# An audio tower: coefficients issued in front of the key rows, a narrower transposition, and biases spread once

## What was changed

In the delta stage the transfer of the coefficients of a turn, with its wait for a free buffer, is moved ahead of the wait and the eight key-row transfers of the turn's first chunk. The transposition of the updates takes 128 columns (two pairs of batches, 64 columns each) in place of 160 consecutive ones. In the batch-expert stage two matmuls spread all eight biases over the partitions, ScalarE multiplies them by the gates on their way out of PSUM, the bias matmul of every tile is dropped, and VectorE adds the bias to the rows of h ahead of each batch's products.

```diff
@@ expert_of_batch: TensorE
+                pe.wait_ge(picked, 32 * B)
+                for part in range(2):
+                    mm = nc.tensor.matmul(psum[6 + part][0:TT, 0:D * B // 2], ones[0:1, 0:TT],
+                                          b_sel[:, part * B // 2:(part + 1) * B // 2, :].rearrange("p b d -> p (b d)"),
+                                          start=True, stop=True)
+                mm.then_inc(bias_psum, 1)
                 pe.wait_ge(gated_ready, 1)
...
-                            nc.tensor.matmul(out, ones[0:1, 0:TT], b_sel[:, bass.ds(2 * i + u, 1), :], start=True, stop=False)
                             mm = nc.tensor.matmul(out, xT[:, u, t * TT:(t + 1) * TT], w_sel[:, bass.ds(2 * i + u, 1), :],
-                                                  start=False, stop=True)
+                                                  start=True, stop=True)
@@ expert_of_batch: ScalarE, ahead of its copies of xT
+                act.wait_ge(gates_kept, 1)
+                act.wait_ge(bias_psum, 1)
+                for b in range(B):
+                    part, at = divmod(b, B // 2)
+                    ins = nc.scalar.activation(bias[0:TT, b, :], psum[6 + part][0:TT, at * D:(at + 1) * D], ACT.Identity,
+                                               scale=gates[0:TT, b:b + 1])
+                ins.then_inc(bias_ready, 1)
@@ expert_of_batch: VectorE
-                chain.add(nc.vector.tensor_tensor(w_sel[:], w_sel[:], spread(gates[:], D), ALU.mult))
-                chain.link(nc.vector.tensor_tensor(b_sel[:], b_sel[:], spread(gates[0:1, :], D), ALU.mult))
+                chain.link(nc.vector.tensor_tensor(w_sel[:], w_sel[:], spread(gates[:], D), ALU.mult))
                 dve.sem_inc(gated_ready, 1)
                 dve.sem_inc(y_free, 2)
+                dve.wait_ge(bias_ready, 1)
...
                     for u in range(2):
+                        rows = h[0:TT, bass.ds((2 * i + u) * NT, NT), :]
+                        chain.link(nc.vector.tensor_tensor(rows, rows, bias[0:TT, bass.ds(2 * i + u, 1), :].broadcast_to(
+                            [TT, NT, D]), ALU.add))
                         dve.wait_ge(y_psum, 2 * i + (u + 1))
@@ delta_rule: buffers
-        u_rows = m.sbuf("u_rows", [128, RING, STREAMS, BS // 2, 96])
+        u_rows = m.sbuf("u_rows", [128, RING, STREAMS, BS // 2, 64])
@@ delta_rule: SyncE
                 def body(c, u, first, turn, half, uses, bank, tile):
+                    if u == 0:
+                        sp.wait_ge(coef_free, turn + 1)
+                        sp.dma_start(coef[:, half].rearrange("p b c k -> p b (c k)"),
+                                     coef_dram[:, :, bass.ds(c, RING), :].rearrange("b p c k -> p b (c k)")
+                                     ).then_inc(coef_ready[half], 16)
                     if not isinstance(c, int):
                         sp.wait_ge(s_psum[1], 2 * (c - RING) + 2)
                     for w in range(4):
...
                             sp.dma_start(k_rows[at:at + C, u, :, :], src).then_inc(rows_ready[u], 16)
-                    if u == 0:
-                        sp.wait_ge(coef_free, turn + 1)
-                        sp.dma_start(coef[:, half].rearrange("p b c k -> p b (c k)"),
-                                     coef_dram[:, :, bass.ds(c, RING), :].rearrange("b p c k -> p b (c k)")
-                                     ).then_inc(coef_ready[half], 16)
@@ delta_rule: VectorE
-                        nc.vector.transpose(u_rows[:, u, x].rearrange("p j k -> p (j k)")[:, 0:160],
-                                            u_pad[:, u, b, :].rearrange("p b k -> p (b k)")[:, 0:160]).then_inc(u_ready[x], 1)
+                        nc.vector.transpose(u_rows[:, u, x], u_pad[:, u, b, :].rearrange("p (j a) k -> p j (a k)", a=2)[:, :, 0:64]
+                                            ).then_inc(u_ready[x], 1)
```

More of the change, by code:

```diff
@@ L798, in expert_of_batch @@
         b_sel = m.sbuf("b_sel", [1, B, D])
+        bias = m.sbuf("bias", [128, B, D])
         xT = m.sbuf("xT", [128, 2, L])
@@ L805, in expert_of_batch @@
             m.sem(s) for s in ("gates_ready", "gated_ready", "xT_ready", "xT_free", "y_psum", "y_free"))
+        bias_psum, bias_ready, gates_kept = (m.sem(s) for s in ("bias_psum", "bias_ready", "gates_kept"))
         per_part = [NEXP * SLOTS * ROW // 128 // ZERO_PARTS, B * L * ACTIVE * D // 128 // ZERO_PARTS]
@@ L920, in _ @@
                 chain.link(nc.vector.tensor_copy(gates[:], psum[5][:, 0:B]))
+                dve.sem_inc(gates_kept, 1)
                 dve.wait_ge(picked, 32 * B)
-                chain.add(nc.vector.tensor_tensor(w_sel[:], w_sel[:], spread(gates[:], D), ALU.mult))
-                chain.link(nc.vector.tensor_tensor(b_sel[:], b_sel[:], spread(gates[0:1, :], D), ALU.mult))
+                chain.link(nc.vector.tensor_tensor(w_sel[:], w_sel[:], spread(gates[:], D), ALU.mult))
                 dve.sem_inc(gated_ready, 1)
                 dve.sem_inc(y_free, 2)
+                dve.wait_ge(bias_ready, 1)
                 after = NTILES + chain.n
                 with dve.Fori(0, B // 2) as i:
-                    chain = Chain(dve, dve_chain, after + 2 * (2 + NT) * i)
+                    chain = Chain(dve, dve_chain, after + 2 * (3 + NT) * i)
                     for u in range(2):
+                        rows = h[0:TT, bass.ds((2 * i + u) * NT, NT), :]
+                        chain.link(nc.vector.tensor_tensor(rows, rows, bias[0:TT, bass.ds(2 * i + u, 1), :].broadcast_to(
+                            [TT, NT, D]), ALU.add))
                         dve.wait_ge(y_psum, 2 * i + (u + 1))
@@ L941, in _ @@
                         chain.settle()
-                    assert chain.n == 2 * (2 + NT)
+                    assert chain.n == 2 * (3 + NT)
 C = 10
```

## What the kernel has to compute

```python
def expert_of_batch(x, Wg, bg, We, be):          # x: 8 x 750 x 128
    scores = softmax(mean(x, axis=1) @ Wg + bg)
    idx = argmax(scores, axis=-1)                # one expert for each batch
    gate = take_along_axis(scores, idx[:, None], axis=-1)
    y = einsum('bsd,bdo->bso', x, We[idx]) + be[idx][:, None, :]
    return gate[:, :, None] * y                  # added to h

def step(S, inp):                                # 750 steps, 8 batches x 8 heads
    qt, kt, vt, bt = inp
    pred = einsum('bhk,bhkv->bhv', kt, S)
    S = S + einsum('bhk,bhv->bhkv', kt, bt * (vt - pred))
    return S, einsum('bhk,bhkv->bhv', qt, S)
```

## Where the time went without the edit

| what | value |
|---|---|
| median time of 3 runs | 2024.82 us |
| the profiled execution: its time, its span | 2028.11 us, 2026.3 us |
| busy share of the span: TensorE, VectorE, ScalarE, GpSimd | 72%, 49%, 47%, 21% |
| loop of the batch experts, 724.5 to 793.5 us: TensorE busy, VectorE busy, granted clock | 68.53 us, 17.00 us, 0.50 |
| its VectorE statistics of one batch | 1.36 us |
| multiplication of the fetched weights by the gates (128 x 1024, VectorE) | 1.23 us |
| delta loop, 1065 to 1440 us: TensorE busy, VectorE busy, granted clock | 282.93 us, 282.54 us, 0.50 |
| first and last transposition of the delta loop start at | 1074.6 us, 1435.3 us |
| eight issues of key rows on the SyncE queue | 3.57 us |

### Profiler output for the unedited kernel

One profiled execution on the slowest core, in us unless ns is written; L12 is line 12 of the kernel. 1 busy time (PEld: TensorE's weight loads), 2 busy tenths in 40 slices (PEclk: granted clock), 3 DMA queues, 4 the chain that ended last, 5 costly groups with the idle time before them and its releaser, 6 DMA issues. The chain is left out here.

```text
span 2026.3 us, 56172 instructions
## 1 busy us (share of the span) xinstructions
PE 1458.4 (72%) x18052; PEld 993.6 (49%) x18052; DVE 997.4 (49%) x3215; ACT 943.0 (47%) x2415; POOL 423.6 (21%) x575
## 2 busy tenths in 40 slices
PE   8654599999999377765546778777767761499991
PEld 4333233333443245543324666666555551499991
DVE  1388122222222423666976777878456663133333
ACT  1143488888887200345322444444332220377770
POOL 0033000000000100004541111111114546255551
PEclk9766699999999555897775555555566555699995
DMA  3012423232320600112442223232101111766656
GB/s 72 4 68 91 82 39 46 46 46 46 46 43 2 264 25 7 28 33 100 170 185 65 78 67 82 63 82 63 26 7 29 32 25 36 247 212 206 207 153 190
DMA packets 152214, 167.82 MB, mean 83 GB/s; under 512 B 47855, under 2 KB 128957, under 8 KB 150206
## 3 DMA queue, kind: packets, MB, share of 16 engines
q1 hardware_dynamic: 132390, 133.98, 24.7%
q0 software_dynamic: 13504, 26.54, 4.1%
q10 hardware_dynamic: 6232, 6.14, 1.1%
HBM read 101.67 MB, written 66.53 MB: 83 GB/s over the span
## 5 line engine op out<-in xcount | busy, mean ns | idle before, releaser
L668 ACT ACTIVATE att_e<-tower_banks,att_guard 125x750 f32<-125x750 f32 x384 | 339.2, 885 | 75.8 <-PE tower_banks L565 71.6
L565 PE MATMUL tower_banks<-att_piece_b,att_piece_a 96*125 96x375 bf16 x768 | 202.5, 351 | 26.7 <-DMA att_piece_b<-head_pieces 10.2
L590 PE MATMUL tower_banks<-att_e,att_values 125*32 125x187 f32 (+2 forms) x2816 | 198.1, 355 | 14.9 <-DVEq L733 14.7
L2101 POOL DMA_INDIRECT result_rows<-experts_y,experts_index x128 | 127.8, 999 | 133.0 <-DVE experts_y L2224 110.7
L1638 POOL DMA_INDIRECT slot_rows<-finish_rows,finish_slot_in x96 | 114.5, 1193 | 166.0 <-ACT finish_rows L1852 106.2
L565 PEld LDWEIGHTS tower_banks<-att_piece_b,att_piece_a 96*125 96x125 bf16 x768 | 81.8, 139 | 130.3 <-ACT att_e L668 99.8
L729 DVE COPY att_values<-attention_values_n 125x64 f32 (+1 forms) x96 | 18.7, 195 | 243.8 <-ACT att_e L668 220.1
L1205 POOL TENSOR_TENSOR coef_products<-delta_values_k_all 128x675 f32 (+8 forms) x72 | 77.9, 1098 | 287.8 <-PEq L1213 226.0
L1447 PE MATMUL tower_banks<-delta_u_rows,delta_k_rows 26*32 26x64 f32 x2400 | 98.2, 307 | 55.3 <-issue 27.4
L1472 ACT ACTIVATE delta_coupling<-tower_banks 128x20 f32<-128x20 f32 x150 | 30.9, 206 | 217.7 <-DVE delta_prod L1530 217.7
L1436 PE MATMUL tower_banks<-delta_kv,delta_state 32*32 32x10 f32 x4800 | 106.6, 205 | 32.0 <-ACT delta_state L1482 24.8
(11 more groups left out here) (258 smaller groups left out, 2718.9 us busy)
## 6 DMA issues: line engine op xcount, KB each, us to landing
routing_w<-moe_w SPq DMA_DIRECT2D x128, 256.0 KB
chunk_coefficients<-coef_out SPq DMA_DIRECT2D x8, 2812.5 KB, 8.3
delta_coef<-chunk_coefficients SPq DMA_DIRECT2D x25, 900.0 KB, 5.2
delta_k_rows<-key_rows SPq DMA_DIRECT2D x600, 5.0 KB
head_pieces<-heads_pieces SPq DMA_DIRECT2D x8, 1125.0 KB, 5.2
att_piece_a<-head_pieces SPq DMA_DIRECT2D x96, 93.8 KB
att_piece_b<-head_pieces SPq DMA_DIRECT2D x96, 93.8 KB
slot_rows<-expert_of_batch_zeros POOLq DMA_DIRECT2D x6, 1290.0 KB, 12.2
```

The lines of the kernel that those rows point to most:

```text
L565: mm = nc.tensor.matmul(psum[2 * (q % 2) + half][0:TT, 0:HALF], piece_a[:, g, q, j * TT:(j + 1) * TT], piece_b[:, g, q, half * HALF:(half ...
L590: mm = nc.tensor.matmul(psum[4 + half][32 * q:32 * q + 32, lo:hi], values[0:TT, s % EBUFS, q, :, :].rearrange("p a f -> p (a f)"), e[0:TT, ...
L668: nc.scalar.activation(e[0:TT, s % EBUFS, q, :].rearrange("p (a t) -> p a t", a=2), psum_banks[0:TT, 2 * (q % 2):2 * (q % 2) + 2, 0:HALF], ...
L2101: nc.gpsimd.indirect_dma_start(pairs_dram, bass.IndirectOffsetOnAxis(index[0:HP, u, k:k + 1], 0), y[0:HP, u, k, :], None, bounds_check=B * ...
```

## A guess before measuring

The prediction took VectorE's waits for coefficients (delta loop) and for TensorE's products (batch experts) to reach the end: 2025 - 33 (coefficients) - 4 (transposition) - 29 (experts) = 1959 us, 8 times in 10 between 1946 and 1975.

## On the chip

The kernel now needs 3.0% less time.

The kernel took 1965.47 us (median of 4 runs, 1960.08 to 1970.27) against 2025.84 us before (4 runs, 2024.17 to 2027.22): the ratio is 0.9702, with a 95% interval of 0.9674 to 0.9729. That is 60.4 us less. The profiled execution of the changed kernel took 1960.08 us, the fastest of its four; so the two traces differ by 68 us, 8 us more than the medians.

What follows compares the result with a forecast made beforehand.

Steps and rivals of the forecast that it cites:

- The main cause: Delta loop and batch experts: one engine waits in every round, stages stand one after another, so savings should reach the end.
- Batch experts, 29 us predicted: Batch-expert stage: dropping the bias matmuls saves 34 us, less 3.5 us for spreading biases and 1.5 us allowance: 29 us.
- halved TensorE's time for a batch from 8.6 to 4.3 us: Batch experts: half of the matmuls are biases; without them a batch takes 4.3 us, 34 us less.
- 4.0 us for VectorE: Batch experts: VectorE's sums, statistics, new addition and gaps take about 4.0 us a batch, just inside TensorE's 4.3 us.
- allowance of 1.5 us for VectorE falling behind: Batch experts: 1.5 us taken off the saving in case VectorE falls behind.
- The 3.5 us for spreading the biases: Batch experts: spreading the biases in front of the loop costs about 3.5 us.
- Coefficients, 33 us predicted: Delta loop: nearly all of VectorE's 37.4 us wait for coefficients goes, except at the very first chunk: about 33 us.
- the prediction's strongest way to end slower: Delta loop: key rows queued behind 900 KB of coefficients come late, stopping TensorE 5 us in 25 turns: about 2090 us.
- hardly ever idle: Delta loop: VectorE is hardly ever idle, except at each turn's first product, which waits for coefficients: 37.4 us in 23 waits.
- the step that took the idle time for the saving: Delta loop: coefficients issued some 4.3 us earlier remove nearly all of VectorE's 37.4 us wait, counted as 33 us saved.
- Transposition, 4 us predicted: Delta loop: the 345 ns transposition loses 33 to 69 ns, met 75 times by a stream: about 4 us.
- one stream's ring: Delta loop: dependences through VectorE, TensorE and ScalarE bound a chunk at about 4.31 us; one transposition per chunk, 75 times.

## Looking back

### Why the prediction was right, and where its terms were off

The prediction said 1959 us, 66 us less; it came to 1965.5 us, 60.4 us less, inside the range. The main cause is the one it gave: two waits of VectorE that came back in every round, 6.0 us a batch for TensorE and some 1.5 us a turn of three chunks for the coefficients, are gone. Without the bias matmuls the batch experts took 46.7 in place of 80.5 us, and with that part alone the kernel came to 0.9816 of before (0.9756 to 0.9877). With the coefficients issued earlier, VectorE's wait for them fell from 37.4 to 3.9 us, and with that part alone the kernel came to 0.9861 (0.9807 to 0.9914). The narrower transposition alone came to 0.9993 (0.9958 to 1.0028).

**Batch experts, 29 us predicted, 33.8 us in the traces: the term was too small.** That the biases would leave TensorE and that VectorE would no longer idle for its products was right. The step that set the new pace was not. The prediction halved TensorE's time for a batch from 8.6 to 4.3 us and let it bind, as if a bias matmul cost what the other one costs. Without biases between them the six matmuls of the first batch took under 3.0 us (727.04 to the sum at 730.00), at the same granted clock of 0.50:

```profile
727.00:730.00 3.00, 2.96 (x14) 2.96 (x15) 0.50 (x2) 0.61 (x1) 0.00 (x0) 0.50 0.00 0
730.00:735.00 5.00, 3.90 (x24) 3.70 (x23) 4.35 (x11) 0.83 (x1) 0.00 (x0) 0.75 0.00 0
735.00:740.00 5.00, 1.57 (x12) 1.39 (x12) 3.83 (x12) 1.33 (x2) 0.00 (x0) 1.00 0.00 0
750.00:755.00 5.00, 3.18 (x15) 2.89 (x15) 3.96 (x11) 0.83 (x1) 0.00 (x0) 0.50 0.00 0
```

These are windows of the changed kernel; columns: stretch, length, busy time (and instructions) of TensorE, its weight loads, VectorE, ScalarE and GpSimd, then the granted clock, DMA share and GB/s. So VectorE and not TensorE sets the pace now, at 4.08 us a batch, whether the clock is 1.00 or 0.50 (rows of 735 and 750); the prediction had 4.0 us for VectorE, nearly right, but took TensorE's 4.3 us for the limit. Its allowance of 1.5 us for VectorE falling behind was not needed, and the first batch gained too. From rows: the first sum starts 9.89 in place of 12.51 us behind the multiplication of the weights, 2.6 us earlier; seven distances of 4.08 in place of 8.60 us give 31.6 us; and from the last sum on the stage takes 0.4 us longer. Together that is 33.8 us. The 3.5 us for spreading the biases were nearly right: the first matmul of the loop stands 6.93 us behind the multiplication of the weights, 3.7 us before, so 3.2 us later.

**Coefficients, 33 us predicted: the wait went as said, its worth was smaller.** The coefficients are issued 8.2 us ahead of the product that needs them; before, it was 5.1 us, of which VectorE waited 1.3. That is 4.4 us earlier, where the forecast said 4.3, and they land 3 us before they are wanted. Key rows that come late and stop TensorE, the prediction's strongest way to end slower, are seen in none of the traces. (25 stops of 5 us on top of 1959 us would have made 2084 us, where it said about 2090.) 33.5 us of the wait vanished in the two traces. (VectorE was not as busy as "hardly ever idle" says, 283 of 373.8 us before; but beside the waits for coefficients, 37.4 us, and for TensorE, 9.6 us, little but short gaps between its instructions is left.) But the step that took the idle time for the saving was only nearly right. Each sixth chunk, where the program's loop begins anew, VectorE now waits 0.4 us for TensorE, and the distance to the chunk before is 4.6 in place of 4.3 us; in the kernel before, the same place was covered by the wait for coefficients. (That the loop's turn makes this pause is read from where it comes; no run took it away.) With the coefficients alone six chunks took 26.30 us, where 6 x 4.31 = 25.86 would have been the full gain: 0.34 us of the difference is this pause, and 0.10 us is one product of VectorE that ran into a copy of GpSimd.

And the wait itself was not a fixed number. A turn of three chunks was set by a round through the SyncE queue: state update, eight issues of key rows, coefficients landing, solution. Where the coefficients landed in 5.2 us, as in the trace of before, the loop took 373.8 us; where they landed in 4.8 us, in a run where only the experts were changed, so with the same delta loop, 362.9 us, and 344.1 us where only the coefficients were moved. So the term is 18.8 us there. Of the 10.9 us between the first two, 5.7 us lie in the regular part of the loop (60 of the 75 chunks), where each turn was 0.28 us shorter, and 4.5 us in the first twelve chunks, which no run explains. In the two traces of before and after it is 31.4 us, with the transposition. Which of the two holds for the runs behind the medians isn't known, as only one run of each kernel has a trace; the 60.4 us of the medians lie between 33.8 + 18.8 + 2.0 = 54.6 and 33.8 + 31.4 = 65.2 us.

**Transposition, 4 us predicted: half of it.** One transposition became 34 ns shorter, at the low end of the 33 to 69 ns named. In the whole change putting it back to 160 columns made the delta loop 2.0 us longer, 344.4 for 342.4 us, and left the time the same within its interval. The prediction's step, 75 x 0.034 = 2.6 us in one stream's ring, holds from chunk 12 on: there six chunks took 26.22 in place of 26.48 us, 2.6 us over 60 chunks, of which 60 x 0.034 = 2.0 us are the transposition itself. The rest fits GpSimd's copies. They fell on one of VectorE's products (coefficients by updates, 0.26 us when alone) more often with the narrow transposition, 34 times in 75 against 29, but lengthened it less, to 0.33 us on average against 0.36. The part of the gain that the whole stage doesn't show was lost in the first twelve chunks, 59.8 us with the narrow transposition and 59.1 us with the wide one; no run explains it.

The sum was nearer than its terms, and that was luck: the experts were 5 us too small, the delta loop 6 us (in the traces) or up to 16 us (with fast transfers) too large, and the two errors offset each other.

### What to carry to other kernels

An engine's idle time in front of a transfer can be a closed round, issue, landing, work, next issue; then its cure is an earlier issue, and its size moves with the transfers, so price it from more than one execution. When a wait that comes in every round is taken out, look for smaller ones that lay behind it: here a pause where, it seems, the loop begins anew, 0.3 to 0.4 us every sixth chunk. Small matmuls that only broadcast a row can cost more than the real ones between which they stand (a batch took 8.60 us with them, under 3.0 us without); a spread made once and an addition by an engine that idles replaced 48 of them.

### What the runs showed of the hardware

- Alternating matmuls with one row and with 128 rows of weights took TensorE 0.72 us each (8.60 us for twelve); the six with 128 rows alone took under 0.5 us each, at the same granted clock of 0.50 (1.2 GHz). No run separates why.
- The granted clock stayed at 0.50 through 69 us in which TensorE was busy 68.53 us with these alternating matmuls. In the changed loop, with the 128-row matmuls alone, it was 0.50 over the first 3 us, with TensorE busy 2.96 us, 0.75 on average over the next 5 us, with 3.90 us busy, and 1.00 (2.4 GHz) from 735 to 740 us, with 1.57 us busy. In the expert loop that bought nothing, since VectorE set the pace.
- A VectorE product with both inputs in SBUF that began 0.2 us or more before the end of a copy of GpSimd ended 0.108 to 0.115 us behind that copy, 34 times in the changed kernel; 22 that began within 0.004 us of a copy, in the kernel with only the coefficients moved, kept their 0.26 us, and the copy took 0.38 in place of 0.26 us. Products with one input in PSUM took 0.26 us at most either way.
- The same 900 KB of coefficients landed in 4.8 us (median of 25) in four of the six traces and in 5.1 and 5.2 us in those of the whole change and the kernel before.
- The transposition of 32 columns fewer saved 34 ns, 1.06 ns a column. The Trainium skill, "VectorE: DVE Perf Modes", section "The three transpose paths", gives 311 ns for 128 x 128 in bf16; here 128 columns of f32 took 311 ns as well.
